# Two graph layers on one core: inputs laid out turned, degrees summed on TensorE, and eight matmuls of ones at the start

### What is the reference?

```python
T = edge_table.reshape(512, 512, 128)
agg = einsum('ij,jh,ijh->ih', adj, x, T)
gi, gh = agg @ w_ih.T + b_ih, x @ w_hh.T + b_hh        # GRU gates, 3 x 128
r, z = sigmoid(ir + hr), sigmoid(iz + hz)
x = layernorm(x + (1 - z) * tanh(in_ + r * hn) + z * x)
h = einsum('ni,hid->hnd', x, W)                        # 4 heads of 32
energy = leaky_relu(s_src[:, :, None] + s_dst[:, None, :], 0.2)   # s_*: h times a
attention = softmax(where(adj > 0, energy, -9e15))
x = layernorm(x + einsum('hij,hjd->hid', attention, h))
```

### Which lines change?

The host lays the inputs out differently. Tile 0 of the matrix comes as a block of its own, tiles 1 to 3 come turned, each as a block of its own; x comes as it was and turned; the weights come turned, and the biases and attention vectors as one array of eight columns. The turns on TensorE and their copies go. The degree of tiles 1 to 3 is now a matmul with a column of ones. `ranks(t)` stands behind `degrees(t)` and `base(1)`, `select(0)` and `select(1)` stand behind `ranks(1)`, `hidden(2)` stands earlier, and the two small weight products write bank 3. Eight matmuls of ones are issued at the start. VectorE does `split_x(1)` later and `held_slots(1)` earlier.

```diff
-            for q in range(2):
-                sp.dma_start(adj_i[:, q], adj_v[:, q]).then_inc(s_adj[q], 16)
+            sp.dma_start(adj_i[:, 0], adj_first).then_inc(s_adj[0], 16)
+            sp.dma_start(adj_t[:, 0], adj_turned[0]).then_inc(s_adj[1], 16)
             sp.dma_start(x_il, x.rearrange("(p q) h -> p q h", q=Q)).then_inc(s_x, 16)
-            for q in range(2, Q):
-                sp.dma_start(adj_i[:, q], adj_v[:, q]).then_inc(s_adj[q], 16)
-            sp.dma_start(whh_sb[:], w_hh.rearrange("(g p) h -> p g h", p=P)).then_inc(s_whh, 16)
-            sp.dma_start(wih_sb[:], w_ih.rearrange("(g p) h -> p g h", p=P)).then_inc(s_wih, 16)
...
+            for t in range(2, Q):
+                sp.dma_start(adj_t[:, t - 1], adj_turned[t - 1]).then_inc(s_adj[t], 16)
+            sp.dma_start(xT[:], x_turned).then_inc(s_xT, 16)
+            sp.dma_start(whhT[:], w_hh).then_inc(s_whh, 16)
+            sp.dma_start(wT[:, 0:3], w_ih).then_inc(s_wih, 16)
+            sp.dma_start(wT[:, 3], w_gat_turned).then_inc(s_wg, 16)
+            sp.dma_start(wcat[:, 0:H].rearrange("p (n d) -> p n d", n=NH), w_gat).then_inc(s_wg, 16)
...
-                act.dma_start(bias_i[:], b_ih.rearrange("(g p) -> p g", p=P)).then_inc(s_bias, 16)
-                act.dma_start(bias_h[:], b_hh.rearrange("(g p) -> p g", p=P)).then_inc(s_bias, 16)
+            act.dma_start(columns_sb[:], columns).then_inc(s_cols, 16)
...
-            def turn(t):
-                pe.wait_ge(s_bits, t)
...
-                    mm = nc.tensor.matmul(turn_bank[:, k * P:(k + 1) * P], adj16[:, t, k * P:(k + 1) * P], ident16[:],
-                                          start=True, stop=True)
+            def degrees(t):
+                pe.wait_ge(s_one, 1)
+                pe.wait_ge(s_bits, t)
                 for k in range(Q):
+                    mm = nc.tensor.matmul(degree_bank[:, t:t + 1], adj_turn[:, t - 1, k * P:(k + 1) * P], ones16[:],
+                                          start=(k == 0), stop=(k == Q - 1))
+                mm.then_inc(s_degp, 1)
...
+            pe.wait_ge(s_ones, 2)
+            for _ in range(8):
+                nc.tensor.matmul(bank[7], ones_adj[:, 0:P], ones_adj[:], start=True, stop=True)
             pe.wait_ge(s_ctri, 1)
             pe.wait_ge(s_cid, 2)
             pe.wait_ge(s_tw, 1)
             base(0)
-            turn(1)
-            select(0)
-            select(1)
+            degrees(1)
             base(1)
             pe.wait_ge(s_step, 2)
             ranks(1)
+            select(0)
+            select(1)
+            degrees(2)
+            ranks(2)
...
+            base(2)
             index(0)
-            turn(2)
+            select(2)
             index(1)
-            base(2)
-            select(2)
+            degrees(3)
             select(3)
-            ranks(2)
-            pe.wait_ge(s_x, 16)
-            for t in range(Q):
-                mm = nc.tensor.transpose(bank[0][:, t * P:(t + 1) * P], x_il[:, t], ident[:])
-            mm.then_inc(s_xTp, 1)
+            ranks(3)
+            base(3)
             select(4)
-            turn(3)
-            base(3)
+            hidden(2, bank[1], range(0, 1))
             index(2)
+            hidden(2, bank[1], range(1, 2))
             select(5)
+            hidden(2, bank[1], range(2, 3))
             select(6)
-            ranks(3)
-            for k in range(3):
-                mm = nc.tensor.transpose(bank[0][:, k * P:(k + 1) * P], whh_sb[:, k], ident[:])
+            hidden(2, bank[1], range(3, 4)).then_inc(s_hnp, 1)
...
-            pe.wait_ge(s_wih, 32)
-            pe.wait_ge(s_hn, 1)
-            for k in range(3):
-                nc.tensor.transpose(bank[1][:, k * P:(k + 1) * P], wih_sb[:, k], ident[:])
-            nc.tensor.transpose(bank[1][:, 3 * P:4 * P], wcat[:, 0:H], ident[:]).then_inc(s_ihp, 1)
+            pe.wait_ge(s_wg, 32)
+            pe.wait_ge(s_abd, 1)
+            pe.wait_ge(s_col, NC)
+            nc.tensor.matmul(bank[3][:, 0:2 * NH], wT[:, 3], a_bd[:].rearrange("p k n -> p (k n)"),
+                             start=True, stop=True).then_inc(s_wap, 1)
...
             row_onehot(0)
-            split_x(1)
+            keep_base(1)
+            held_slots(1)
             dve.wait_ge(s_mid, 2)
             col_onehot(0)
-            keep_base(1)
-            held_slots(1)
+            row_onehot(1)
             col_onehot(1)
-            row_onehot(1)
             dve.wait_ge(s_toff, Q)
             edge_index(0)
             keep_base(2)
             held_slots(2)
+            col_onehot(2)
             edge_index(1)
             row_onehot(2)
-            col_onehot(2)
+            split_x(1)
```

More of the change, by code:

```diff
@@ L25, with build_gnn @@
 PAIRW = 2 * CAP + 64
-def build_gnn(nc, x, adj, edge_table, w_ih, w_hh, b_ih, b_hh, w_gat, a_gat, out):
+def build_gnn(nc, x, x_turned, adj, adj_first, adj_turned, edge_table, w_hh, w_ih, w_gat, w_gat_turned, columns, out):
     N, H = x.shape
     Q = N // P
-    NH, _, D = w_gat.shape
+    _, NH, D = w_gat.shape
     G = 4
@@ L52, in build_gnn @@
         adj_i = sb("adj_i", [P, Q, N], I32)
-        wih_sb = sb("wih_sb", [P, 3, H])
-        whh_sb = sb("whh_sb", [P, 3, H])
+        adj_t = sb("adj_t", [P, Q - 1, N], I32)
         wcat = sb("wcat", [P, H + 2 * NH])
-        a_col = sb("a_col", [P, 2])
+        columns_sb = sb("columns_sb", [P, 8])
+        a_col = columns_sb[:, 6:8]
         wcc = sb("wcc", [P, H + 2 * NH])
-        bias_i = sb("bias_i", [P, 3])
-        bias_h = sb("bias_h", [P, 3])
+        bias_i = columns_sb[:, 0:3]
+        bias_h = columns_sb[:, 3:6]
         bias_rz = sb("bias_rz", [P, 2])
@@ L82, in build_gnn @@
         prefix = sb("prefix", [P, N], F16)
-        adj16 = sb("adj16", [P, Q, N], F16)
+        adj16 = sb("adj16", [P, N], F16)
+        ones16 = sb("ones16", [P, 1], F16)
         adj_turn = sb("adj_turn", [P, Q - 1, N], F16)
@@ L183, in build_gnn @@
         base_bank = bank[6][:, 0:3]
-        turn_bank = bank[4]
-        rank_bank = bank[5]
+        degree_bank = bank[0]
+        rank_banks = [bank[4], bank[5]]
         idx_bank = bank[7]
@@ L240, in hg_at @@
             return (bank[0], bank[1], bank[7])[c // 4][:, (c % 4) * P:(c % 4 + 1) * P]
-        s_x = sem("s_x"); s_adj = [sem(f"s_adj{q}") for q in range(Q)]; s_whh = sem("s_whh"); s_wih = sem("s_wih")
-        s_bias = sem("s_bias"); s_ac = sem("s_ac")
+        s_x = sem("s_x"); s_adj = [sem(f"s_adj{q}") for q in range(Q)]; s_whh = sem("s_whh"); s_wih = sem("s_wih"); s_wg = sem("s_wg"); s_adjd = sem("s_adjd")
+        s_cols = sem("s_cols"); s_one = sem("s_one")
         s_c0 = sem("s_c0"); s_cmask = sem("s_cmask"); s_cid = sem("s_cid"); s_ctri = sem("s_ctri"); s_slotc = sem("s_slotc")
@@ L251, in build_gnn @@
         s_xres = sem("s_xres"); s_xlo = sem("s_xlo")
-        s_xTp = sem("s_xTp"); s_xT = sem("s_xT"); s_hhp = sem("s_hhp"); s_hhT = sem("s_hhT"); s_ihp = sem("s_ihp")
-        s_ihT = sem("s_ihT"); s_abd = sem("s_abd"); s_wap = sem("s_wap"); s_wa = sem("s_wa")
+        s_xT = sem("s_xT")
+        s_abd = sem("s_abd"); s_wap = sem("s_wap"); s_wa = sem("s_wa")
         s_sq = sem("s_sq"); s_totp = sem("s_totp"); s_flag = sem("s_flag"); s_emp = sem("s_emp"); s_emp16 = sem("s_emp16")
@@ L298, in _ @@
             with sp.If(sparse == 0):
+                sp.dma_start(adj_i[:, 1:Q], adj_v[:, 1:Q]).then_inc(s_adjd, 16)
                 for b in range(NBUF):
@@ L364, in _ @@
         def _(act):
-            with nc.allow_non_contiguous_dma(reason="768 biases"):
-                act.dma_start(bias_i[:], b_ih.rearrange("(g p) -> p g", p=P)).then_inc(s_bias, 16)
-                act.dma_start(bias_h[:], b_hh.rearrange("(g p) -> p g", p=P)).then_inc(s_bias, 16)
+            act.dma_start(columns_sb[:], columns).then_inc(s_cols, 16)
             act.wait_ge(s_pad, 1)
@@ L373, in bits @@
                 act.wait_ge(s_adj[t], 16)
-                nc.scalar.activation(adj16[:, t], adj_i[:, t], ACT.Square, accum_out=tot_in[:, 3, t:t + 1])\
-                    .then_inc(s_bits, 1)
+                dst, src = (adj16[:], adj_i[:, 0]) if t == 0 else (adj_turn[:, t - 1], adj_t[:, t - 1])
+                nc.scalar.activation(dst, src, ACT.Square, accum_out=tot_in[:, 3, t:t + 1]).then_inc(s_bits, 1)
             def keep_degree(t):
[L379 to L385, removed]
+                if t > 0:
+                    act.wait_ge(s_degp, t)
+                    src = degree_bank[:, t:t + 1]
+                else:
+                    act.wait_ge(s_bits, Q)
+                    src = tot_in[:, 3, 0:1]
+                nc.scalar.copy(deg16[:, t:t + 1], src).then_inc(s_deg, 1)
             def positions(t):
@@ L390, in positions @@
                 act.wait_ge(s_rank, t)
-                nc.scalar.activation(posm[:, t], rank_bank, ACT.Identity, bias=tot_in[:, 1, t:t + 1]).then_inc(s_posT, 1)
+                nc.scalar.activation(posm[:, t], rank_banks[t % 2], ACT.Identity, bias=tot_in[:, 1, t:t + 1]).then_inc(s_posT, 1)
```

(67 more changed lines are left out.)

19 lines of the change are left out of this document (4 added, 15 removed).

### Where does the old version spend its time?

The page is one execution under the profiler, slowest core; times in us unless marked ns, Lnnn a source line. Parts: engine busy times, 40 slices in busy tenths (PEclk is TensorE's granted clock), DMA queues, the critical chain, the costliest instruction groups (busy, mean ns, idle before and its releaser), DMA issues.

```text
span 59.8 us, 1537 instructions
## 1 busy us (share of the span) xinstructions
PE 42.8 (72%) x563; PEld 37.0 (62%) x563; DVE 40.1 (67%) x155; ACT 27.1 (45%) x63; POOL 12.9 (22%) x26
## 2 busy tenths in 40 slices
PE   0001199799799999999999878969979899920000
PEld 0000186677589969659899757959769699910000
DVE  3967969699996108470239936975698649999630
ACT  0720657947992796502394317691670073000100
POOL 1930000671777677500000040000000000000000
PEclk9999999999999999999999999999999999998555
DMA  0564995012033111220000000000000430000033
GB/s 0 140 164 99 340 347 96 0 49 44 5 80 55 47 44 44 55 44 0 0 0 0 0 0 16 0 0 0 0 11 0 91 85 0 11 0 0 11 93 88
DMA packets 4617, 3.08 MB, mean 51 GB/s; under 512 B 2016, under 2 KB 3808, under 8 KB 4608
## 3 DMA queue, kind: packets, MB, share of 16 engines
q1 hardware_dynamic: 3488, 2.30, 13.6%
q0 software_dynamic: 320, 0.66, 4.8%
q10 hardware_dynamic: 800, 0.00, 0.7%
HBM read 2.43 MB, written 0.26 MB: 45 GB/s over the span
## 4 chain that ended last, share of the span: by engine, by line
DVE 43%; PE 27%; DMA 10%; issue 6%; ACT 6%; SPq 1%; DVEq 1%; ACTq 0%
DMA x_parts<-in_x 10%; DVE colhot L1010 9%; PE bank L611 6%; PE bank L632 5%; PE bank L762 3%; ACT h_parts L467 2%; DVE st L1142 2%; DVE x1n L1248 2%; DVE held L994 2%; PE bank L811 2%; DVE vals L1227 2%; DVE zmax L1215 2%; DVE zmax_f L1212 2%; DVE rowhot L999 2%; PE bank L652 1%
## 5 line engine op out<-in xcount | busy, mean ns | idle before, releaser
L347 POOL DMA_INDIRECT edge<-in_L_gnn_edge_table,eidx x10 | 10.0, 1001 | 11.3 <-DVE eidx L1018 8.8
L611 PE MATMUL bank<-x_parts,colhot 128*128 128x128 bf16 x120 | 8.2, 219 | 0.0
L611 PEld LDWEIGHTS bank<-x_parts,colhot 128*128 128x128 f16 x120 | 7.5, 98 | 0.3
L811 PE MATMUL bank<-h_parts,colhot 128*128 128x128 bf16 x120 | 7.6, 218 | 0.0
L811 PEld LDWEIGHTS bank<-h_parts,colhot 128*128 128x128 f16 x120 | 7.1, 96 | 0.2
L1010 DVE TENSOR_TENSOR colhot<-bank,slot_mid 128x512 f16<-128x512 f32 x8 | 5.3, 682 | 0.0
L577 PE MATMUL bank<-rowhot,posm 128*128 128x128 f16 (+1 forms) x48 | 4.1, 229 | 0.5 <-DVE colhot L1010 0.4
L536 PE MATMUL bank<-prefix,upper 128*128 128x2 f16 x1 | 0.2, 163 | 5.8 <-DVE prefix L1031 5.8
L374 ACT ACTIVATE adj<-adj_i 128x512 f16<-128x512 int32 x4 | 2.5, 636 | 3.4 <-DMA adj_i<-in_adj 3.4
L459 ACT ACT_TABLE_LOAD x3 | 3.8, 1283 | 0.1
L400 ACT COPY xr<-bank 128x512 f32<-128x512 f32 (+1 forms) x6 | 3.3, 545 | 1.2 <-PE bank L620 1.2
(11 more groups left out here) (181 smaller groups left out, 104.8 us busy)
## 6 DMA issues: line engine op xcount, KB each, us to landing
adj_i<-in_adj SPq DMA_DIRECT2D x4, 256.0 KB, 5.8
x_parts<-in_x SPq DMA_DIRECT2D x1, 256.0 KB, 6.3
x1n<-x SPq DMA_DIRECT2D x4, 64.0 KB, 2.1
out<-out_sb SPq DMA_DIRECT2D x2, 128.0 KB, 2.1
whh_sb<-in_L_gnn_w_hh SPq DMA_DIRECT2D x1, 192.0 KB, 6.8
wih_sb<-in_L_gnn_w_ih SPq DMA_DIRECT2D x1, 192.0 KB, 6.0
edge<-in_L_gnn_edge_table,eidx POOLq DMA_INDIRECT x10, 2.6
wcat<-in_L_gnn_W SPq DMA_DIRECT2D x1, 64.0 KB, 6.3
```

The costliest lines, as they stand in the source:

```text
L347: nc.gpsimd.indirect_dma_start(out=edge[:, c], out_offset=None, in_=edge_table, in_offset=bass.IndirectOffsetOnAxis(ap=eidx[:, c:c + 1], a ...
L611: nc.tensor.matmul(x_bank[k % 2][:, i * P:(i + 1) * P], cols_at(jb, c), x3[:, s, jb], start=(jb == 0 and s == 0), stop=(jb == Q - 1 and s ...
L811: mm = nc.tensor.matmul(hg_at(c), cols_at(jb, c), h3[:, s, jb], start=(g == 0 and s == 0 and c % 4 == 0 and jb == 0), stop=False, skip_gro ...
```

### How long did it take before?

| what | before |
|---|---|
| time, median of 3 runs | 62.72 us (62.6 to 62.73) |
| profiled execution: own time / span | 61.61 us / 59.8 us |
| TensorE matmul busy | 42.8 us (72%) |
| VectorE busy | 40.1 us (67%) |
| ScalarE busy | 27.1 us (45%) |
| GpSimd busy | 12.9 us (22%) |
| granted TensorE clock, 0 to 48 us / 48 to 59.8 us | 1.00 / 0.79 |
| chain that ended last | VectorE 43%, TensorE 27%, DMA 10%, issue 6%, ScalarE 6% |

### What was expected?

VectorE was taken to bound the kernel from about 8 to 18 us, then TensorE until the first aggregation. Gains of 1.7 us there and 0.3 us earlier summed to 2.0 us, giving 60.7 us, range 59.7 to 61.7 us.

### Faster or slower?

Faster: a run takes 4.9% less time than it did.

The changed kernel takes 58.94 us (median of 10 runs, 58.6 to 59.24), beside 62.4 us for the kernel before (10 runs, 61.47 to 62.73). The ratio is 0.9511, with a 95% interval of 0.9462 to 0.956. It is taken from undisturbed runs alone, so it stands for a little less (about 3.0 us) than the 3.46 us between the medians. The forecast was 60.7 us (2.0 us under the 62.72 us of three runs) with a range down to 59.7 us: the direction was right, but against the 2.0 us forecast the gain was half as large again by the ratio, and more than that by the medians.

The account below looks back on a forecast made before the run.

Parts of the forecast that it names:

- the packed stretch: TensorE from 18 us to the first aggregation: four transposes removed, four hidden(2) matmuls moved earlier, 1.69 us, nearly all reaching the end.
- the early part: Before 18 us, VectorE working almost without pause on one-hot tiles: little gain expected, 0.3 us from early tiles landing sooner.
- by the second index both are level: VectorE's early chain: tile 1's slots done but first split of x owed; first column one-hot near 8.7 against 8.62 us.
- the early tiles may land some 0.3 us sooner: Early loads: without bias and attention loads in four-byte pieces, tiles land some 0.3 us sooner and VectorE's chain gains that.
- the four-byte pieces: Bias and attention loads at the start: their removal may land the early tiles some 0.3 us sooner.
- the start at half rate: TensorE's slow start: first ranks take 1.23 us, the next 0.71 us; the ones should bring the first near the second.
- the longer line before select(0): select(0) now waits behind degree sums, ScalarE's copy, base(1) and ranks(1); first column one-hot near 8.7 us against 8.62 us.
- The rival: Turned tile late or line before select(0) too costly: VectorE's chain 2.5 us later, about 63.2 us; chance of slower 0.05.

### Why was the prediction right and wrong?

**The main cause.** The gain has two halves of nearly the same size. One is TensorE's packed stretch, in which TensorE runs without a pause up to the first aggregation: four weight transposes are gone and four matmuls of hidden(2) are moved to before it. It is 1.50 us shorter in the traces (27.80 - 18.05 = 9.75 us against 24.93 - 16.68 = 8.25 us), and with that work put back alone the kernel took 60.58 us in its one run with an undisturbed clock, 1.64 us more than 58.94 us.

The other half, 1.37 us, is won before that stretch begins. It needs the early landing of the tiles, which came from two changes: each matrix tile lies in a block of its own instead of interleaved with the others ("blocks"), and biases and attention vectors come as one array instead of six loads of four-byte elements ("packed small loads"). With the tiles interleaved again, and all else as changed, the stretch started at 19.76 us instead of 16.68 us and the kernel took 61.82 us. On the kernel before, blocks and packed small loads together gave little, 61.61 us beside 62.10 us. More came of it with either of two means: the eight matmuls of ones at TensorE's start ("the ones"), behind which most of the next matmuls ran at full rate, or the new order, without the turns of the tiles on TensorE. In the traces the packed stretch started at 18.05 us in the kernel before, 17.77 us with the landing alone, 17.04 us with landing and ones, 17.03 us with landing and new order (turns gone, no ones), and 16.68 us with all. Each of the two alone is worth some 0.7 us on top of the landing, and the second one 0.35 us more. These starts are from one execution each, and they vary: two variants of the kernel before with the same median of 62.0 to 62.1 us had 17.73 and 18.70 us. The order of the steps is better shown than their size.

**Right: the packed stretch.** The prediction added 0.48 + 0.11 + 0.55 + 0.55 = 1.69 us from the chain of waits, and said nearly all would reach the end. The stretch got shorter by 1.50 us between the traces, and putting the work back cost 1.6 us, in one run with the ones and one without. The small difference shows too: the attention product went from 0.18 to 0.32 us in the chain, and the sum of the totals from 0.12 to 0.22 us.

**Wrong: the early part, 0.3 us against 1.37 us.** The prediction's sum had 1.7 us for the packed stretch and 0.3 us for all that comes before it. The step that failed is "VectorE by then has done the slots of tile 1, but owes the first split of x, so by the second index both are level", with "the early tiles may land some 0.3 us sooner". Tile 1 was squared at 4.24 us instead of 6.46 us, 2.2 us sooner, not 0.3 us. VectorE was never level: its first column one-hot, forecast near 8.7 us, started at 7.82 us (8.62 us before), its fifth at 11.89 us (13.24 us before), its tenth and last at 16.61 us (17.98 us before). The prediction gave the blocks no effect at all and looked for the gain in the four-byte pieces alone. With the tiles interleaved again in the changed kernel, and nothing else undone, it took 61.82 us, nearly the time of the kernel before; with the four-byte pieces put back 59.82 us, and 59.08 us in its lowest run. The blocks were the larger part, though their size belongs to the new order: in the old order the same blocks alone gave nothing (62.02 us beside 61.91 us). The two loading changes need each other: from 2 to 6 us the DMA engines moved 146 GB/s in the kernel before, 178 GB/s with blocks alone, 245 GB/s with packed small loads alone, and 319 GB/s with both.

**Half right: the start at half rate.** The prediction saw that the first ranks took 1.23 us and the next 0.71 us, and expected the ones to bring the first near the second; it became 0.87 us. The ones don't bring this in every execution: with them, and the later work put back, which changes nothing so early, the first ranks took 1.23 us. But the prediction counted that only as payment for the longer line before select(0), at the first one-hot. That was read rightly for the first one-hot, which starts at 7.83 us without ones and 7.82 us with them. What it left out is everything behind: selections and ranks up to 12 us. There the half rate holds VectorE back once the data come early. With the ones added, the old order with the early landing went from 61.61 to 60.73 us (some 0.4 us against the lower two of its four runs); with the ones taken out, the changed kernel went from 58.94 to 59.17 us. In the new order TensorE has the turns off its hands. The line before select(0) was not what held the first one-hot in the changed kernel either: select(0) waited last for VectorE's row one-hot of tile 0, behind the ones and base(0). The clock's two levels are told as durations here: 1280 columns of ranks in 1.23 us or 0.71 us. The Trainium skill, "TensorE: Matmul & The Clock Gate", section "What's actually happening", says that the slow state of 1.2 GHz is the default and that activity releases the clock to 2.4 GHz. The traces agree in the durations, slow first and fast later; the profile's clock row reads 1.00 there all the same.

**The rival.** The prediction named as the other side a turned tile that lands late, before a longer line to select(0), for 63.2 us, with VectorE's chain 2.5 us later (by its own sum 2.0 us would have used up the gain). With the tiles interleaved tile 1 was squared at 7.33 us, the first column one-hot started at 10.56 us, 1.9 us later than in the kernel before, and the packed stretch 1.7 us later. The shorter packed stretch made up for that, at 61.82 us. It did not happen in the change because its blocks came with it.

**A loss that was not forecast.** Between VectorE's second set of moments and ScalarE's square root the changed kernel has 0.40 us (38.38 to 38.78 us) where the kernel before had 0.09 us (41.37 to 41.46 us). The gain had been 2.99 us at the second group's gates (39.63 us against 36.64 us) and is 2.68 us behind it. ScalarE's wait in which the profile shows no releaser is 0.36 us in the traces of all five kernels that have both the new order and the packed small loads. It is 0.04 to 0.05 us in the six others, the new order with the six small loads among them. Why is not known.

**What stays open.** The ones alone on the kernel before, with its late landing, were not tried, nor the new order alone. Why rows of 2 KB at a stride of 8 KB land later, and why they landed later still in the changed kernel than in the kernel before (tile 0 at 5.86 against 4.39 us), was not taken apart; tile 0 came 0.45 us later with packed small loads alone (4.84 us) than without them (4.39 us), which no theory here explains. The runs of the kernel before spread over 1.3 us and those of the changed one over 0.6 us; one profile of each does not show what varies.

### What carries over to other kernels?

Data that land sooner are worth little to an engine that isn't ready: try the earlier landing together with what makes that engine faster before dropping either. Here blocks or packed loads alone gave nothing and both together some 0.5 us, and with the ones or the new order on top the packed stretch started 1.0 us sooner, with both 1.4 us. Put independent matmuls where the engine waits for its neighbour: it frees the packed stretch (1.50 us here). The granted clock stayed up in all runs of the changed kernel, but the place of these matmuls is no guard: it fell with the small loads undone. When a change reorders early work behind a load, read the landing time of that load in both layouts first; the same reordering nearly lost everything with interleaved tiles.

### What did the runs show of the hardware?

- The layout of a load in HBM moved its landing by up to 3 us at 256 KB: in the changed kernel tile 1 was squared at 4.24 us from a block and at 7.33 us from interleaved rows of 2 KB (in the kernel before the same layouts differed by 0.7 us, 5.79 against 6.46 us; the 7.33 us are from one of the higher runs). The Trainium skill, "DMA: Bandwidth & Descriptors", section "Latency and other measured facts", has slow copies for row pitches at large powers of two, in figures that start at 512 KiB, and names a padded pitch or contiguous tiles as the remedy. No run here shows such pitches; at 8 KB contiguous tiles landed sooner too.
- Six loads of four-byte elements, 4 KB in all, delayed tiles of 256 KB: with them tile 1 was squared at 5.81 us, without at 4.24 us. The trace has 800 packets on ScalarE's queue with them and 144 without, and 2880 against 2560 on SyncE's. The Trainium skill, "DMA: Bandwidth & Descriptors", section "Why small descriptors are slow (HBM only)", names a fixed overhead per packet; no run here prices one packet.
- The two effects add up to more than their parts, in one execution each on the kernel before: the rate from 2 to 6 us was 146 GB/s with neither cured, 178 with blocks, 245 with packed small loads, 319 with both.
- The granted clock can fall to half in the middle of a kernel: 12 of 14 runs with the later work put back had a mean clock of at most 0.944, against 0.961 to 0.985 in all runs of the changed kernel. But two of four runs with the small loads undone had 0.919 and 0.929 too, without that work moved. With the later work put back it fell behind two microseconds in which TensorE was busy 0.51 and 0.41; the changed kernel had one with 0.37 and one with 0.54 and kept its clock. That the idle time caused the fall is not shown.
- The clock row reads 1.00 at the start of every kernel here, while the same matmuls take more time at first: in the kernel before with both loading changes four turns of 128 columns took 0.59 us at 5.36 us, and 0.38 us at the same place behind the ones. With the tiles interleaved 1280 columns of ranks still took 1.27 us at 13.28 us, with the row at 1.00.
